# An audio tower on eight cores: compact filter bands, loads cut and reordered, and a new order of attention and weight preparation

## The diff under test

- The bands shrink from 704 to 396 columns by sharing the overlap of the two first-level bands, and are used on 128 partitions: rows 66 to 127 are zeros, set by VectorE with rows 64 and 65, which a small load of ScalarE's queue then fills. `keep_clock` reads a constant of the runtime instead of a tile that VectorE sets; there are 7 ahead of the bands in place of 8.
- The load of `small` (identity, biases) moves from ScalarE's queue to SyncE's, behind the second sequence. The q and k weights come as two loads, one for each half of the heads.
- TensorE turns the first normalised sequences before `tokens(3)`. Sequence 1 is normalised on VectorE. ScalarE makes the two casts for the mask and keeps q and k of the first half of the heads before it normalises sequences 2 and 3. The scores of unit 0 go ahead of the turns of sequences 2 and 3.
- Three of the four weight sums move to VectorE, in a row behind the shift of unit 1; scaling and signs follow earlier. TensorE's order from the third unit on is written out, with the turn of the first quantised sequence ahead of the values of unit 4. VectorE normalises and quantises sequence 1 before it divides sequence 2.

```diff
-BANDS = 704
+BANDS = N + 2 + 2 * T
+UNPADDED = 64
 PW = B // 2 * T
 BY_DVE = 2
-WARM = 8
+WARM = 7
...
-        fb = sb("fb", [HALF1, BANDS])
-        f1 = fb[:, 0:2 * N].rearrange("p (b n) -> p b n", n=N)
-        f2 = fb[:, 2 * N:2 * N + 2 * T].rearrange("p (b t) -> p b t", t=T)
+        fb = sb("fb", [P, BANDS])
+        f1 = fb[:, 0:N + 2]
+        f2 = fb[:, N + 2:BANDS].rearrange("p (b t) -> p b t", t=T)
...
-        wqk = sb("wqk", [P, CK, 2 * C])
+        wqk = sb("wqk", [P, NT, CK, 2 * P])
...
-            sp.dma_start(fb[:], bands).then_inc(c_taps, 16)
-            for j in range(B):
+            sp.dma_start(fb[0:UNPADDED], bands[0:UNPADDED]).then_inc(c_taps, 16)
+            for j in range(2):
                 sp.dma_start(xin[:, j], x[j].rearrange("(p c) d -> p c d", c=2)).then_inc(x_in[j], 16)
-            sp.dma_start(wqk[:], wqkT.rearrange("(c p) n -> p c n", p=P)).then_inc(c_wqk, 16)
+            sp.dma_start(small[:], early).then_inc(c_early, 16)
+            for j in range(2, B):
+                sp.dma_start(xin[:, j], x[j].rearrange("(p c) d -> p c d", c=2)).then_inc(x_in[j], 16)
+            for m in range(NT):
+                sp.dma_start(wqk[:, m], wqkT[:, m].rearrange("p (c n) -> p c n", c=CK)).then_inc(c_wqk[m], 16)
...
-                    pe.matmul(bank[at], idle[:].broadcast_to((P, P)), idle[:].broadcast_to((P, 512)), start=True, stop=True, skip_group_check=True)
+                    pe.matmul(bank[at], nc.const_aps.tensor(1.0, (P, P), BF16), nc.const_aps.tensor(1.0, (P, 512), BF16), start=True,
+                              stop=True, skip_group_check=True)
...
-                pe.wait_ge(xn_done, j + 1)
+                if j == 1:
+                    pe.wait_ge(xn_dve, 1)
+                else:
+                    pe.wait_ge(xn_done, (1, 0, 2, 3)[j])
...
-                at, tokens = (n % 2) * C + (n // 2) * P, slice(pair * PW, (pair + 1) * PW)
+                at, tokens = n % 2 * P, slice(pair * PW, (pair + 1) * PW)
+                if pair == 0 and n % 2 == 0:
+                    pe.wait_ge(c_wqk[n // 2], 16)
                 if pair:
                     pe.wait_ge((q_kept, k_kept)[n % 2], n // 2 + 1)
                 for c in range(CK):
-                    mm = pe.matmul(bank[(6, 7, 4, 5)[n]][:, 0:PW], wqk[:, c, at:at + P], xT[:, c, tokens], start=c == 0, stop=c == 1)
+                    mm = pe.matmul(bank[(6, 7, 4, 5)[n]][:, 0:PW], wqk[:, n // 2, c, at:at + P], xT[:, c, tokens], start=c == 0, stop=c == 1)
...
-                pe.wait_ge(w_first, 1)
-                pe.wait_ge(w_abs, 3)
+                pe.wait_ge(w_first, 3)
+                pe.wait_ge(w_abs, 1)
...
-            pe.wait_ge(c_fill, 1)
             keep_clock(WARM, 6)
 
-            pe.wait_ge(c_taps, 16)
+            pe.wait_ge(c_taps, 32)
             for c in range(2):
                 for b in range(2):
-                    mm = pe.matmul(bank[7][:, c * 2 * T:(c + 1) * 2 * T], f1[:, b, c:N:2], f2[:, b].unsqueeze(1).broadcast_to((HALF1, 2, T)),
+                    mm = pe.matmul(bank[7][:, c * 2 * T:(c + 1) * 2 * T], f1[:, 2 * b + c:2 * b + c + N - 1:2], f2[:, b].unsqueeze(1).broadcast_to((P, 2, T)),
                                    start=b == 0, stop=b == 1)
             mm.then_inc(TT_pe, 1)
             keep_clock(1, 6)
             pe.wait_ge(TT_done, 1)
-            for j in range(B):
-                tokens(j)
+            tokens(0)
+            tokens(1)
+            keep_clock(2, 6)
+            tokens(2)
             pe.wait_ge(c_early, 16)
-            keep_clock(2, 6)
             turn_xn(0)
             keep_clock(1, 6)
             turn_xn(1)
-            keep_clock(1, 6)
-            pe.wait_ge(c_wqk, 16)
+            tokens(3)
             pe.wait_ge(xT_done, 2)
             for n in range(4):
                 project(0, n)
+            pe.wait_ge(q_kept, 1)
+            keep_clock(2, 6)
+            pe.wait_ge(c_cast, 2)
+            pe.wait_ge(c_causal, 1)
+            scores(0)
             turn_xn(2)
             turn_xn(3)
-            pe.wait_ge(c_cast, 3)
-            scores(0)
             scores(1)
             pe.wait_ge(xT_done, B)
             for n in range(4):
...
             project_v(0)
             project_v(1)
             turn_scores(0)
...
+            scores(2)
+            sum_weights()
+            turn_scores(1)
+            pe.wait_ge(c_v, 2)
+            values(0)
+            scores(3)
+            turn_scores(2)
+            values(1)
+            scores(4)
+            turn_o(0)
+            turn_scores(3)
+            values(2)
+            scores(5)
+            turn_scores(4)
+            values(3)
+            scores(6)
+            turn_o(1)
+            turn_scores(5)
+            pe.wait_ge(oT_kept, B // 2)
+            project_v(2)
+            project_v(3)
+            scores(7)
+            turn_xd(0)
+            values(4)
+            turn_scores(6)
+            values(5)
+            turn_scores(7)
+            turn_o(2)
+            values(6)
+            keep_clock(2, 3)
+            values(7)
+            keep_clock(3, 3)
+            turn_o(3)
             turn_xd(1)
...
-            act.dma_start(small[:], early).then_inc(c_early, 16)
-            act.wait_ge(c_fill, 2)
+            act.wait_ge(c_pad, 1)
+            act.dma_start(fb[UNPADDED:HALF1], bands[UNPADDED:HALF1]).then_inc(c_taps, 16)
+            act.wait_ge(c_fill, 1)
             act.activation(unused[:], ones[0:1, 0:1], ACT.Exp)
             act.wait_ge(TT_pe, 1)
             act.copy(TT[:], bank[7][:, 0:4 * T].rearrange("p (c t) -> p c t", t=2 * T)[:, :, 0:T]).then_inc(TT_done, 1)
             act.wait_ge(c_early, 16)
+            act.copy(rows[:, 0:9 * T].rearrange("p (n t) -> p n t", t=T), idf[0:T, 0:T].unsqueeze(1).broadcast_to((T, 9, T))).then_inc(c_cast, 1)
+            act.copy(rows[:, 9 * T:10 * T], idf[0:T, 0:T]).then_inc(c_cast, 1)
             first_norm(0)
-            first_norm(1)
             keep_xT(0)
             keep_xT(1)
+            keep_qk(0, 0)
+            keep_qk(0, 1)
             first_norm(2)
             first_norm(3)
-            for n in range(4):
-                keep_qk(0, n)
+            keep_qk(0, 2)
+            keep_qk(0, 3)
             keep_xT(2)
             keep_xT(3)
             for n in range(4):
                 keep_qk(1, n)
+            absolute()
             act.wait_ge(c_v, 1)
             act.wait_ge(c_half, 1)
             keep_v(0)
-            absolute(0)
             exponentials(0)
-            absolute(1)
             exponentials(1)
-            absolute(2)
-            for n in range(2, UNITS):
-                exponentials(n)
-                if n == UNITS - 2:
-                    keep_o(n // NT - 1)
-                    continue
-                if n == UNITS - 1:
-                    keep_xd(0)
-                    continue
-                if n % NT == 0:
-                    keep_o(n // NT - 1)
-                if n == UNITS // 2:
-                    keep_v(1)
-                if n == 3:
-                    sign_weights(0, 0)
-                if n == 4:
-                    sign_weights(0, 1)
-                if n == 5:
-                    sign_weights(1, 0)
-            keep_o(B - 1)
+            exponentials(2)
+            keep_o(0)
+            sign_weights(0, 0)
+            sign_weights(0, 1)
+            exponentials(3)
+            sign_weights(1, 0)
+            exponentials(4)
+            keep_o(1)
+            sign_weights(1, 1)
+            exponentials(5)
+            keep_v(1)
+            keep_xd(0)
+            exponentials(6)
+            keep_o(2)
+            exponentials(7)
+            keep_o(3)
...
-            def absolute():
-
-                dve.wait_ge(c_w1, 16)
-                dve.tensor_reduce(wsum[:, 0, 0:1], w1[:, 0], AX_X, ALU.add, apply_absolute_value=True).then_inc(w_first, 1)
+            def absolute(n):
+
+                i, h = n // 2, n % 2
+                dve.wait_ge((c_w1, c_w2)[i], 16)
+                dve.tensor_reduce(wsum[:, i, h:h + 1], (w1, w2)[i][:].rearrange("p c n -> p (c n)")[:, h * F:(h + 1) * F], AX_X, ALU.add,
+                                  apply_absolute_value=True).then_inc(w_first, 1)
...
-            dve.memset(idle[:], 1.0).then_inc(c_fill, 1)
+            dve.memset(fb[UNPADDED:P], 0.0).then_inc(c_pad, 1)
             dve.memset(ones[:], 1.0).then_inc(c_fill, 1)
 
-            dve.wait_ge(c_early, 16)
-            dve.tensor_copy(rows[:, 0:9 * T].rearrange("p (n t) -> p n t", t=T),
-                            idf[0:T, 0:T].unsqueeze(1).broadcast_to((T, 9, T))).then_inc(c_cast, 1)
-            dve.tensor_copy(rows[:, 9 * T:10 * T], idf[0:T, 0:T]).then_inc(c_cast, 1)
             first_stats(0)
             first_stats(1)
             first_shift(0)
+            dve.wait_ge(y_rstd, 2)
+            dve.tensor_scalar(xn[:, 1], bank[1][0:T, 0:C], y_mv[:, 1, 0:1], y_rs[:, 1:2], ALU.subtract, ALU.mult).then_inc(xn_dve, 1)
             first_stats(2)
```

(97 more changed lines are left out.)

## The computation

```python
y = jnp.swapaxes(x, 1, 2)
for _ in range(2):
    y = _afb1d_low(y, h0)              # 8 taps, stride 2: 256 -> 131 -> 69
h = jnp.swapaxes(y, 1, 2)
h = h + attention(layernorm(h), W, b)  # 16 heads of 16, causal softmax
h = h + ffn(layernorm(h), w1, conv_w, conv_b, w2)

def bit_linear(x, w):                  # rows of x to 8 bits, w to -1, 0, 1
    s = 127 / clip(max|x| per row, 1e-5)
    t = 1 / clip(mean|w|, 1e-5)
    return (clip(round(x*s), -128, 127)/s) @ (clip(round(w*t), -1, 1)/t).T
# ffn: bit_linear to 1024, a 3-tap depthwise convolution, silu, bit_linear to 256
```

## The kernel as it stood

| what | value |
|---|---|
| time, median of 3 runs | 76.55 us (76.46 to 76.60) |
| profiled execution, its own time | 76.43 us |
| span of the profiled core (core 1) | 74.5 us |
| span of the cores | 72.7 to 74.5 us |
| busy, share of the span | TensorE 88%, VectorE 70%, ScalarE 49%, GpSimd 34% |
| chain that ended last | TensorE 59%, VectorE 29%, issue 4%, ScalarE 3% |
| loads | 4.37 MB read, 270 to 353 GB/s in most of the first 17 us |

### Profiler output for the unedited kernel

How to read it: one execution, slowest core, us unless ns; L and a number is a source line. 1 busy time by engine, 2 the same in 40 slices (tenths; PEclk the granted TensorE clock), 3 DMA queues, 4 the chain that set the end, 5 groups by cost and what they waited for, 6 DMA issues and landing times.

```text
span 74.5 us, 1500 instructions; the slowest of 8 cores (72.7 to 74.5 us)
## 1 busy us (share of the span) xinstructions
PE 65.7 (88%) x546; PEld 49.4 (66%) x546; DVE 52.0 (70%) x150; ACT 36.9 (49%) x83; POOL 25.2 (34%) x40
## 2 busy tenths in 40 slices
PE   4999999899999999999999999959889989578620
PEld 2385564899968889889678667827677665165500
DVE  1040267599900557799997599999987999999740
ACT  3401007960629972453099637997869873204000
POOL 7800036295498000302032035143222125902500
PEclk9999999999999999999999999999999999999999
DMA  1899999982000000000000000000000000000033
GB/s 14 270 134 273 295 303 315 353 315 83 0 0 0 0 0 9 0 0 4 0 0 9 0 4 0 0 0 0 0 9 0 0 0 0 0 0 0 1 75 76
DMA packets 3137, 4.74 MB, mean 64 GB/s; under 512 B 229, under 2 KB 2041, under 8 KB 3131
## 3 DMA queue, kind: packets, MB, share of 16 engines
q1 hardware_dynamic: 2892, 4.49, 21.1%
q10 hardware_dynamic: 239, 0.16, 0.9%
HBM read 4.37 MB, written 0.28 MB: 62 GB/s over the span
## 4 chain that ended last, share of the span: by engine, by line
PE 59%; DVE 29%; issue 4%; ACT 3%; POOL 1%; DVEq 1%
PE pair L275 14%; PE pair L223 7%; PE pair L229 7%; PE pair L247 5%; PE pair L290 5%; PE pair L255 5%; DVE sl L774 4%; PE pair L345 3%; DVE hq L817 3%; PE pair L303 3%; PE pair L273 3%; DVE sl L778 2%; PE pair L390 2%; DVE sl L788 2%; DVE u L810 2%
## 5 line engine op out<-in xcount | busy, mean ns | idle before, releaser
L223 PE MATMUL pair<-idle 128*128 128x512 bf16 x48 | 16.6, 428 | 0.9 <-DVE idle L825 0.9
L345 PE MATMUL pair<-xdT,w 128*128 128x138 f32 x64 | 10.8, 291 | 1.8 <-DVE sl L778 0.9
L275 PE MATMUL pair<-k,qblk 128*128 128x69 f32 x80 | 12.3, 288 | 0.0
L345 PEld LDWEIGHTS pair<-xdT,w 128*128 128x128 f32 x64 | 9.3, 190 | 4.0 <-DVE sl L778 2.3
L275 PEld LDWEIGHTS pair<-k,qblk 128*128 128x128 f32 x80 | 11.6, 192 | 0.0
L950 POOL TENSOR_TENSOR qblk<-q,small 128x552 f32<-128x552 f32 x6 | 7.5, 1274 | 3.2 <-ACT q L490 3.2
L697 DVE TENSOR_REDUCE mx<-pair 128x5 f32<-128x345 f32 x8 | 4.1, 510 | 5.8 <-PE pair L275 5.8
L529 ACT ACTIVATE sl<-pair,small,taps_w 128x138 f32<-128x138 f32 x16 | 7.2, 461 | 1.6 <-PE pair L345 1.6
L273 PE MATMUL pair<-causal,rows 69*128 69x69 bf16 x40 | 7.9, 198 | 0.0
L223 PEld LDWEIGHTS pair<-idle 128*128 128x128 bf16 x48 | 4.9, 107 | 4.3 <-issue 1.6
L958 POOL TENSOR_TENSOR h<-att,yb 69x256 f32<-69x256 f32 x4 | 2.9, 722 | 13.3 <-DVE att L714 13.2
(11 more groups left out here) (92 smaller groups left out, 124.3 us busy)
## 6 DMA issues: line engine op xcount, KB each, us to landing
xin<-in_x SPq DMA_DIRECT2D x4, 256.0 KB, 6.4
w<-in_w1T SPq DMA_DIRECT2D x1, 1024.0 KB, 11.1
w<-in_w2T SPq DMA_DIRECT2D x1, 1024.0 KB, 12.8
wqk<-in_wqkT SPq DMA_DIRECT2D x1, 512.0 KB, 7.9
wv<-in_wvT SPq DMA_DIRECT2D x1, 256.0 KB, 8.4
fb<-in_bands SPq DMA_DIRECT2D x1, 181.5 KB
big<-in_late SPq DMA_DIRECT2D x1, 162.5 KB, 7.8
out<-res SPq DMA_DIRECT2D x1, 128.0 KB
```

The costliest lines, as they stand in the source:

```text
L223: pe.matmul(bank[at], idle[:].broadcast_to((P, P)), idle[:].broadcast_to((P, 512)), start=True, stop=True, skip_group_check=True)
L275: mm = pe.matmul(bk[:, c * T:(c + 1) * T], qblk[:, m, j, c * P:(c + 1) * P], k[:, m, tok(j)], start=False, stop=c == QC - 1, skip_group_ch ...
L345: mm = pe.matmul(bank[FFN_BANKS[n % len(FFN_BANKS)]][:, 0:width(g)], w1[:, c, m * P:(m + 1) * P], xdT[:, c, toks(g)], start=c == 0, stop=c ...
```

## A guess before measuring

Bounds in turn: the way to the first projection (until 13.39 us), TensorE's full queue (to about 37 us), VectorE's chain to the end. 1.9 + 0.5 - 0.2 = 2.2 us gained from 76.55 us: 74.4 us predicted, between 73.2 and 76.0.

## Timing with the edit

The edit saved 1.3% of the run time.

| | before | after |
|---|---|---|
| time, median of 20 executions | 76.69 us | 75.25 us |
| lowest | 75.39 us | 75.02 us |
| ratio of the times, 95% interval | | 0.9866 (0.9828 to 0.9904) |
| profiled execution, its own time | 76.43 us | 76.74 us |
| span of its slowest core | 74.5 us | 74.9 us |

The kernel became faster: 1.44 us by the medians (a ratio of 0.981), 1.3% by the ratio with its interval. The two differ because the ratio leaves out executions more than 1.5% above the fastest of their kernel, and that takes out most of the old kernel's ordinary ones.

What follows compares the result with a forecast made beforehand.

Steps and rivals of the forecast that it cites:

- The bands fill the array, and the clock rises earlier: Start of the kernel: band products done near 5.5 us instead of 6.4, with TensorE's clock rising earlier.
- The first projection starts at 11.5 us in place of 13.39 us, 1.9 us: Way to the first projection: earlier sequence 1 load and its normalising by one VectorE operation win 1.9 us.
- TensorE's work up to 37 us stays the same, so those 1.9 us reach the end of attention: TensorE's full queue after the first projection: only its order changes, so the 1.9 us are kept through attention.
- The late order wins 0.5 us: End of attention to first side taps (49.31 us): quantise(1) ahead of attended(2) and an earlier last Sign win 0.5 us.
- the weight sums lose 0.2 us: Three weight sums in a row on VectorE, which sum_weights on TensorE awaits: about 0.2 us lost.
- The strongest way to a slower kernel: TensorE idles for small and x loads; lower level doubles projection's 2.12 us, as much in scores: 77.4 us; slower 0.09.

## Looking back

### Why the prediction had the sign and not the size

The main cause of the measured gain is that no core gets TensorE's upper clock level late any more, because the band products now fill all 128 partitions of the array. With 66 partitions put back and all else new the kernel took 76.60 us, the old kernel beside it 76.69 us and the new one 75.25 us. Cores that came late, with a span of 74.4 us or more though their granted clock shows no fall (mean above 0.99), made up 33 of 112 in the old kernel, 13 of 32 in the new one with 66 partitions put back, and 0 of 160 in the new one; the late core of the old profile was 1.29 us behind an ordinary one. The time is that of the slowest of eight cores, so one late core costs all of it. The new order by itself bought nothing that the time shows. One thing stays open: with padded bands in one load and the old order the kernel took 75.36 and 75.42 us in two executions, and 76.39 and 76.73 us in two others with one late core each, and what made these late isn't known.

- *The bands fill the array, and the clock rises earlier.* Right, and shown: by the durations of its matmuls seven cores of the old profile reached the upper level by about 6.2 us and core 1 only at about 9.4 us, although TensorE had not paused since 0.94 us. In the new one all eight had it by about 6.6 us, and with 66 partitions put back two cores got it only past 9 us. The Trainium skill, in "TensorE: Matmul & The Clock Gate", section "What's actually happening", says that "the default state is throttled, and activity releases the throttle", and that the moment of the change isn't tied to the kernel's start. The traces agree, with about 3.9 to 9.4 us on the eight cores of the old profile.
- *The first projection starts at 11.5 us in place of 13.39 us, 1.9 us.* This term of the sum was mis-sized. It took the late core, which the profile shows because it is the slowest, as the kernel. The start did come at 10.7 to 11.6 us on all eight cores, but seven of the old kernel's eight cores already had it at 11.5 to 12.1 us. For the time the step can be worth no more than the distance from the late core to the slowest ordinary one, 1.25 us (13.39 against 12.14 us); on an ordinary core, core 7, it was 0.88 us.
- *TensorE's work up to 37 us stays the same, so those 1.9 us reach the end of attention.* This step failed. On core 7 the 0.88 us were gone at the scores of unit 0 (0.06 us later than before). These need a bias that VectorE's queue held behind a wait for GpSimd: two dummy matmuls filled a part of TensorE's wait (0.60 us, until 13.71 us), and then it stood idle for another 0.65 us. The order of a queue on another engine was changed, and with it what TensorE waits for. With the bias moved ahead of that wait, 0.4 us came back on ordinary cores, and the kernel took 75.36 us, no less, since the slowest core stayed at 73.3 to 73.5 us; a core with that span that was profiled started its first projection late (11.89 us), behind a wait of 0.32 us for the load of the q and k weights.
- *The late order wins 0.5 us, the weight sums lose 0.2 us.* The first is right in size by luck. From the second projection to the first side taps core 7 went from 30.87 to 30.31 us, 0.56 us less, in three parts. Up to the end of the last shift it lost 0.26 us, for the last maximum now waits 0.87 us behind the normalisation of sequence 1. From there to the division of the last sequence's attended rows, where the quantising of sequence 1 was moved ahead, it won 0.19 us (4.49 to 4.30 us), for VectorE now waits 0.83 us there for an addition of GpSimd. The other 0.63 us lie behind that, where VectorE runs the same operations as before: 0.51 us of them are the normalisation of sequence 2 alone, which in both profiles runs beside GpSimd's addition. Before, on core 7, the two started 0.05 us apart:

```profile
44.85 0.91 DVE L671 TENSOR_SCALAR x<-h,h_mv,h_rs 69x256 f32<-69x256 f32 x1
44.90 0.72 POOL L958 TENSOR_TENSOR h<-att,yb 69x256 f32<-69x256 f32 x1
```

After, GpSimd's addition started 0.16 us behind, and the normalisation took 0.40 us:

```profile
45.11 0.40 DVE L687 TENSOR_SCALAR x<-h,h_mv,h_rs 69x256 f32<-69x256 f32 x1
45.27 0.83 POOL L976 TENSOR_TENSOR h<-att,yb 69x256 f32<-69x256 f32 x1 [0.29 <-DVE att L730]
```

No step of the prediction holds this. The term for the weight sums is wrong: from the first v projection to the first turn of attended rows it took 9.16 us before and 9.15 us after, so nothing waited for the sums.
- *The strongest way to a slower kernel: TensorE idles, and the clock stays low through projections and scores.* It happened in part, and later than thought. On the profiled core 3 the granted clock was 1.00 from 14.6 to 17.0 us and 0.52 from 17.0 to 20.5 us, behind the waits ahead of the scores:

```profile
14.60:17.00 2.40, 2.39 (x27) 2.40 (x28) 2.31 (x6) 1.00 (x5) 1.98 (x2) 1.00 0.96 331
17.00:20.50 3.50, 3.50 (x20) 3.50 (x19) 2.36 (x4) 0.47 (x2) 0.56 (x1) 0.52 0.12 39
```

(columns: stretch, its length, busy us of TensorE, its weight loads, VectorE, ScalarE and GpSimd, granted clock, share and rate of the DMA). The second projection, 2.10 us on an ordinary core, then took 3.23 us:

```profile
18.22 3.23 PE L257 MATMUL pair<-xT,wqk 128*128 128x138 f32 x16
```

Such a core, with a mean clock below 0.98, came up 9 times in 160 in the new kernel and made 7 of the 20 executions 76.6 us or longer, which a median of 20 hardly shows. With the old order it came up on none of 144 cores, the two of one execution at 0.86 aside, as long as the bands came in one load. So the new order seems to have a price, and which part of it was not tried. Other cores of the profiled execution had the same 0.65 us of waiting and no fall, so the wait alone doesn't settle it. The 77.4 us that the prediction put on this case do not follow from its own terms: the 2.12 us of the projection doubled, and as much in the scores, on top of 74.4 us are 78.6 us.

The sum by what was measured: the span of the slowest core, at the median, was 74.8 us in 14 executions of the old kernel and 73.35 us in 20 of the new one. That is 1.45 us, against 1.44 us between the medians of the times, and the late cores account for it: the slowest ordinary core of the two profiles has a span of 73.3 us before and 73.2 us after, so the 0.27 us of core 7 are not in the time.

### What to carry to other kernels

On several cores, put the trace's slowest core beside an ordinary one before any of its marks goes into a sum: what makes one core late may be worth removing, but it is not a length that all cores get back. A matmul that leaves a large part of the array's partitions empty can hold the clock's rise back while TensorE warms up; zeros on the empty partitions were nearly free here (eight passes took 2.04 us without them and 2.05 us with them), as long as nothing that the products wait for goes out later for it: with 704 columns of zeros to set first, the load of the last two rows left at 1.76 us, and the old kernel took 78.68 us. When work on one engine is moved ahead, look through the queues of the others for what it now waits behind.

### What the runs showed of the hardware

The lower level at the start doesn't show in the granted clock. The late core's stretch, in which a token pass took 0.43 us, twice the later 0.22 us, reads 1.00:

```profile
6.70:9.40 2.70, 2.70 (x8) 1.55 (x8) 0.61 (x2) 0.00 (x0) 0.00 (x0) 1.00 0.98 291
```

The fall near 17 us, later, does show. So at the start the level has to be read from durations: 512 columns took 0.43 us at the lower one and 0.22 us at the upper one.

A band pass over 66 partitions costs what one over 128 costs: eight took 1.11 us at the upper level in both kernels (core 5 before, core 3 after). The time of the clock's rise is all that the empty partitions are seen to change.

GpSimd's root of one column took 1.19 us in place of 0.55 us while VectorE's fill, which reads two tiles, was running. The Trainium skill, in "GPSIMD Engine Reference", section "Specifications", says that GpSimd shares its path to the on-chip memory with VectorE and contends with operations that have two inputs there; this trace agrees, with 0.64 us lost by one operation. It depends on the moment: on the seven cores that show it the fill began 0.06 to 0.07 us behind the root, and on core 6, where it began 0.25 us behind, the root took 0.55 us.
